# Mamba stage: the sum over the states of the first channel half moves to TensorE, the second half's products to GpSimd

## The edit

TensorE adds the first half's 16 products in PSUM banks 4 and 5 by identity matmuls, after `u * D` (`accumulate`); the gate reads them there. For the second half GpSimd makes the product and the sum, but for n = 10, 11 and 12, where VectorE still makes the product. Preparation of the next batch keeps to banks 6 and 7, and ScalarE's turns at emptying them move to fit.

```diff
--- before.py
+++ after.py
@@ -1673,7 +1673,7 @@
 
 S_SEMS = ["var1", "rstd1", "var2", "rstd2", "xn2", "xnT_ps", "xnT", "pad", "taps", "conv_ps", "conv", "u", "ud", "z_ps", "z",
           "low_ps", "low", "c_stored", "c_row0", "c_row1", "bT_ps", "bT", "delta_ps", "abs", "relu", "soft", "delta", "du", "duT_ps", "duT", "scaled", "da",
-          "drive", "scan", "prod", "y_sum", "gated", "y_ps", "x_new"]
+          "drive", "scan", "prod", "summed", "y_sum", "gated", "y_ps", "x_new"]
 NSTATE = 16
 PREP = 6
 Y_ROWS_AT, GATHERED_AT = 13571, 16384
@@ -1688,13 +1688,39 @@
     return [(b, n) for b in range(k.B) for n in range(NSTATE)]
 
 
-def gate_bank(w):
-    return (6, 4)[w]
+DVE_BOTH = (10, 11, 12)
+
+
+def products_of_dve(N):
+
+    b, n = N // NSTATE, N % NSTATE
+    return N + 1 + len(DVE_BOTH) * b + sum(1 for m in DVE_BOTH if m <= n)
+
+
+def sums_of_pool(N):
+
+    b, n = N // NSTATE, N % NSTATE
+    return 2 * (N + 1) - len(DVE_BOTH) * b - sum(1 for m in DVE_BOTH if m <= n)
+
+
+def conv_bank(q, c, g):
+    return 6 + g if q else 4 + 2 * c + g
+
+
+def gate_bank(q, w):
+    return 6 if q else (6, 4)[w]
 
 
 def rates_bank(q):
-
-    return 4 if q else 0
+    return 6 if q else 0
+
+
+def delta_bank(q, c):
+    return 6 if q else 4 + 2 * c
+
+
+def input_bank(q, pair):
+    return 6 + pair % 2 if q else 4 + pair
 
 
 def pe_mamba(nc, k, pe, sm, moe):
@@ -1717,7 +1743,7 @@
         bank_reader[6], bank_reader[7] = ("xnT", 2 * q + 1), ("xnT", 2 * q + 2)
 
     def convolve(q, c, g):
-        bank = 4 + 2 * c + g
+        bank = conv_bank(q, c, g)
         take_banks(bank)
         if c == 0 and g == 0:
             pe.wait_ge(sm["xnT"], 2 * q + 2)
@@ -1729,7 +1755,7 @@
         bank_reader[bank] = ("conv", 4 * q + 2 * c + g + 1)
 
     def gate_input(q, w):
-        at = gate_bank(w)
+        at = gate_bank(q, w)
         take_banks(at, at + 1)
         for g in range(2):
             mm = nc.tensor.matmul(k.ps[:, at + g, :], k.WinT[:, (2 + w) * P:(3 + w) * P],
@@ -1761,7 +1787,7 @@
             bank_reader[at] = ("bT", q + 1)
 
     def delta(q, c):
-        at = 4 + 2 * c
+        at = delta_bank(q, c)
         take_banks(at, at + 1)
         pe.wait_ge(sm["low"], q + 1)
         for g in range(2):
@@ -1771,10 +1797,10 @@
         bank_reader[at] = bank_reader[at + 1] = ("relu", 2 * q + c + 1)
 
     def input_to_tokens(q, r):
-        take_banks(4 + 2 * r, 5 + 2 * r)
+        take_banks(input_bank(q, 2 * r), input_bank(q, 2 * r + 1))
         pe.wait_ge(sm["du"], 2 * q + 2)
         for t in range(4 * r, 4 * r + 4):
-            bank = 4 + t // 2
+            bank = input_bank(q, t // 2)
             for c in range(2):
                 mm = nc.tensor.transpose(k.ps[:, bank, (t % 2) * 256 + c * P:(t % 2) * 256 + (c + 1) * P],
                                          k.soft[:, c, t * P:(t + 1) * P], k.ident[:])
@@ -1805,6 +1831,20 @@
             mm = nc.tensor.matmul(k.ps[:, 2 * c + t // 4, (t % 4) * P:(t % 4 + 1) * P],
                                   k.duT[:, 8 * (b % 2) + t, c * P:(c + 1) * P], k.diag[N % 2][:, t, :], start=True, stop=True)
         mm.then_inc(sm["drive"], 1)
+
+    def accumulate(N):
+        b, n = N // NSTATE, N % NSTATE
+        if n == 0:
+            take_banks(4, 5)
+            pe.wait_ge(sm["ud"], 2 * b + 1)
+            for g in range(2):
+                nc.tensor.matmul(k.ps[:, 4 + g, :], k.ident[:], half(k.y_sum[b % 2][:, 0, :], g), start=True, stop=False)
+            bank_reader[4] = bank_reader[5] = ("gated", 2 * b + 1)
+        pe.wait_ge(sm["prod"], products_of_dve(N) - (n in DVE_BOTH))
+        for g in range(2):
+            mm = nc.tensor.matmul(k.ps[:, 4 + g, :], k.ident[:], half(k.h[:, 2 * (n % 2), :], g), start=False,
+                                  stop=(n == NSTATE - 1))
+        mm.then_inc(sm["summed"], 1)
 
     tokens(0)
     for c in range(2):
@@ -1829,6 +1869,7 @@
         if N + 1 < len(steps):
             drive(N + 1, 0)
             drive(N + 1, 1)
+        accumulate(N)
         if n == 2 and b >= 1:
             results(b - 1)
         if q < k.B:
@@ -1868,7 +1909,7 @@
             act.wait_ge(sm["low_ps"], q)
             act.wait_ge(sm["bT_ps"], q)
             act.wait_ge(sm["du"], 2 * q)
-        nc.scalar.activation(half(k.u[:, c, :], g), k.ps[:, 4 + 2 * c + g, :], ACT.Identity, bias=k.conv_w[:, c, 4:5])\
+        nc.scalar.activation(half(k.u[:, c, :], g), k.ps[:, conv_bank(q, c, g), :], ACT.Identity, bias=k.conv_w[:, c, 4:5])\
             .then_inc(sm["conv"], 1)
 
     def activate(q):
@@ -1896,14 +1937,15 @@
         act.wait_ge(sm["z_ps"], 2 * q + w + 1)
         if q >= 2:
             act.wait_ge(sm["y_ps"], 2 * (q - 1))
-        at = gate_bank(w)
+        at = gate_bank(q, w)
         nc.scalar.activation(k.z[q % 2][:, w, :], both(k.ps[:, at:at + 2, :]), ACT.Silu).then_inc(sm["z"], 1)
 
     def take_delta(q, c):
         act.wait_ge(sm["delta_ps"], 2 * q + c + 1)
         if q >= 1:
             act.wait_ge(sm["duT_ps"], 4 * q)
-        delta_ps = both(k.ps[:, 4 + 2 * c:6 + 2 * c, :])
+        at = delta_bank(q, c)
+        delta_ps = both(k.ps[:, at:at + 2, :])
         nc.scalar.activation(k.soft[:, c, :], delta_ps, ACT.Abs, bias=k.s_cols[:, 2 + c:3 + c])\
             .then_inc(sm["abs"], 1)
         nc.scalar.activation(k.delta[q % 2][:, c, :], delta_ps, ACT.Relu,
@@ -1921,7 +1963,8 @@
         for g in range(2):
             act.wait_ge(sm["duT_ps"], 4 * q + 2 * r + g + 1)
             at = 8 * (q % 2) + 4 * r + 2 * g
-            nc.scalar.activation(both(k.duT[:, at:at + 2, :]), k.ps[:, 4 + 2 * r + g, :], ACT.Copy).then_inc(sm["duT"], 1)
+            nc.scalar.activation(both(k.duT[:, at:at + 2, :]), k.ps[:, input_bank(q, 2 * r + g), :], ACT.Copy)\
+                .then_inc(sm["duT"], 1)
 
     def decay(N):
         b, n = N // NSTATE, N % NSTATE
@@ -1972,12 +2015,13 @@
         if q < k.B:
             if n == 1:
                 take_tokens(q)
-            if n in (2, 3, 5, 6):
-                at = (2, 3, 5, 6).index(n)
-                take_convolved(q, at // 2, at % 2)
+            if n in (2, 5):
+                take_convolved(q, n // 3, 0)
+                take_convolved(q, n // 3, 1)
+            if n == 6:
+                take_gate(q, 0)
+                activate(q)
             if n == 7:
-                activate(q)
-                take_gate(q, 0)
                 take_gate(q, 1)
             if n == 8:
                 take_low(q)
@@ -1998,12 +2042,15 @@
 
 def dve_mamba(nc, k, dve, ch, sm, moe):
 
-    def gate(b):
-        dve.wait_ge(sm["y_sum"], 32 * (b + 1))
+    def gate(b, c):
         dve.wait_ge(sm["z"], 2 * b + 2)
-        for c in range(2):
-            z = k.z[b % 2][:, c, :]
-            nc.vector.tensor_tensor(z, z, k.y_sum[b % 2][:, c, :], ALU.mult).then_inc(sm["gated"], 1)
+        z = k.z[b % 2][:, c, :]
+        if c == 0:
+            dve.wait_ge(sm["summed"], NSTATE * (b + 1))
+            nc.vector.tensor_tensor(z, z, both(k.ps[:, 4:6, :]), ALU.mult).then_inc(sm["gated"], 1)
+        else:
+            dve.wait_ge(sm["y_sum"], sums_of_pool(NSTATE * (b + 1) - 1))
+            nc.vector.tensor_tensor(z, z, k.y_sum[b % 2][:, 1, :], ALU.mult).then_inc(sm["gated"], 1)
 
     def add_results(b):
         for g in range(2):
@@ -2030,12 +2077,14 @@
         for c in range(2):
             dve.wait_ge(sm["da"], N * 2 + c + 1)
             dve.wait_ge(sm["drive"], N * 2 + c + 1)
-            if N >= 2:
-                dve.wait_ge(sm["y_sum"], N * 2 - 3 + c)
+            if N >= 2 and c == 0:
+                dve.wait_ge(sm["summed"], N - 1)
+            if N >= 2 and c == 1:
+                dve.wait_ge(sm["y_sum"], sums_of_pool(N - 2))
             nc.vector.tensor_tensor_scan(k.h[:, 2 * (n % 2) + c, :], k.da[:, 2 * (n % 2) + c, :], both(k.ps[:, 2 * c:2 * c + 2, :]),
                                          0.0, ALU.mult, ALU.add).then_inc(sm["scan"], 1)
-        if n == 0 and b >= 1:
-            gate(b - 1)
+        if n in (0, 1) and b >= 1:
+            gate(b - 1, n)
         if n == 3 and b >= 1:
             add_results(b - 1)
         if n == 12 and b + 1 < k.B:
@@ -2043,11 +2092,12 @@
         if 1 <= n <= 13 and b + 2 < k.B:
             norm_piece(b + 2, n - 1)
         dve.wait_ge(sm["c_row%d" % (N % 2)], 16 * (N // 2 + 1))
-        for c in range(2):
+        for c in range(2 if n in DVE_BOTH else 1):
             dve.wait_ge(sm["scan"], N * 2 + c + 1)
             h = k.h[:, 2 * (n % 2) + c, :]
             nc.vector.tensor_tensor(h, h, k.c_rows[N % 2], ALU.mult).then_inc(sm["prod"], 1)
-    gate(k.B - 1)
+    gate(k.B - 1, 0)
+    gate(k.B - 1, 1)
     add_results(k.B - 1)
     dve.wait_ge(sm["x_new"], 2 * k.B)
 
@@ -2065,7 +2115,8 @@
         if N == 1:
             sp.wait_ge(moe["combined"], 8)
         if N >= 2:
-            sp.wait_ge(sm["prod"], 2 * (N - 1))
+            sp.wait_ge(sm["prod"], products_of_dve(N - 2))
+            sp.wait_ge(sm["y_sum"], sums_of_pool(N - 2) - 1)
```

(19 more changed lines are left out.)

## The program it belongs to

```python
u = jax.nn.silu(jnp.swapaxes(xc, 1, 2))                 # after the causal convolution
dt_low, Bc, Cc = jnp.split(u @ W_xproj.T, [DT_RANK, DT_RANK + D_STATE], axis=-1)
delta = jax.nn.softplus(dt_low @ W_dt.T + b_dt)
A = -jnp.exp(A_log)
def step(h, inp):
    dt, bt, ct, ut = inp
    dA = jnp.exp(dt[..., None] * A)
    h = dA * h + (dt * ut)[..., None] * bt[:, None, :]
    y = jnp.einsum('bdn,bn->bd', h, ct)
    return (h, y)
y = ys + u * D_param
y = y * jax.nn.silu(z)
return resid + y @ W_out.T
```

## Where the time went without the edit

| what | value |
|---|---|
| time, median of 3 | 3020.56 us |
| profiled execution: time, span | 3026.59 us, 3024.5 us |
| mean granted TensorE clock of the span | 0.942 |
| first and last scan begin at | 1838.4 us, 2323.8 us |
| idle of VectorE before scans, ended by TensorE's drive | 21.7 us, once |
| the same, ended by ScalarE's decay | 18.6 us in 3 stretches |

### Its profile

How to read it: one execution, slowest core, us unless ns; L and a number is a source line. 1 busy time by engine, 2 the same in 40 slices (tenths; PEclk the granted TensorE clock), 3 DMA queues, 4 the chain that set the end, 5 groups by cost and what they waited for, 6 DMA issues and landing times.

```text
span 3024.5 us, 54384 instructions
## 1 busy us (share of the span) xinstructions
PE 2621.5 (87%) x20224; PEld 1704.4 (56%) x20224; DVE 2024.6 (67%) x4632; ACT 1698.9 (56%) x3282; POOL 903.9 (30%) x931
## 2 busy tenths in 40 slices
PE   7999999999999999579997658787875969999979
PEld 4666766676676667564446536666764632333325
DVE  5666566656656664268883346999998868887845
ACT  4776566666666665241212227777864436677762
POOL 1000012001100110452224455767876212322220
PEclk9999999999999999799998778898988979999999
DMA  5000000000000001120002121121221540110000
GB/s 185 2 2 2 2 6 6 2 1 6 6 2 2 8 3 44 41 67 10 9 9 62 48 56 42 64 70 64 71 70 56 200 140 2 58 36 24 2 2 29
DMA packets 79941, 114.22 MB, mean 38 GB/s; under 512 B 10109, under 2 KB 48172, under 8 KB 79680
## 3 DMA queue, kind: packets, MB, share of 16 engines
q1 hardware_dynamic: 71488, 97.07, 9.8%
q0 software_dynamic: 8192, 13.67, 1.6%
HBM read 77.66 MB, written 35.78 MB: 38 GB/s over the span
## 4 chain that ended last, share of the span: by engine, by line
PE 26%; issue 13%; POOL 9%; DVE 5%; another core or an unknown queue 4%; ACT 3%; DMA 1%; SPq 0%; POOLq 0%; ACTq 0%; DVEq 0%
POOL arena L2097 7%; PE ps L2326 4%; PE ps L1205 3%; PE ps L1399 3%; PE ps L2297 2%; PE ps L2284 2%; ACT arena L2406 2%; PE ps L2288 2%; PE ps L1408 1%; PE ps L699 1%; PE ps L688 1%; PE ps L1196 1%; DVE Wqkv L2447 1%; POOL arena L996 1%
## 5 line engine op out<-in xcount | busy, mean ns | idle before, releaser
L400 ACT ACTIVATE arena<-arena 128x640 f32<-128x640 f32 (+7 forms) x512 | 393.3, 770 | 177.0 <-DVE arena L502 173.1
L502 DVE CUSTOM_DVE_ANT_0 arena<-ps,causal 128x512 f32<-128x512 f32 (+3 forms) x512 | 282.4, 588 | 293.3 <-PE ps L278 255.8
L387 ACT ACTIVATE arena<-ps 128x512 f32<-128x512 f32 (+1 forms) x640 | 334.8, 548 | 211.4 <-PE ps L291 192.0
L2447 DVE TENSOR_REDUCE Wqkv<-ps 128x2 f32<-128x1024 f32 (+2 forms) x320 | 345.2, 1113 | 88.0 <-PE ps L2288 60.6
L291 PE MATMUL ps<-ident,arena 128*128 128x128 f32 x2304 | 345.0, 282 | 35.1 <-ACT arena L400 18.0
L2097 POOL TENSOR_TENSOR arena<-arena,W 128x1024 f32<-128x1024 f32 x128 | 332.7, 2620 | 137.0 <-DVE W L2049 137.0
L1805 PE MATMUL ps<-rope,arena 128*128 128x128 f32 x2048 | 283.5, 301 | 97.7 <-ACT rope L1944 50.4
L2406 ACT ACTIVATE arena<-ps 128x1024 f32<-128x1024 f32 (+1 forms) x320 | 291.9, 939 | 134.0 <-PE ps L2297 131.0
L580 POOL COPY arena<-arena 128x512 f32<-128x512 f32 x64 | 39.4, 616 | 1018.1 <-DVE arena L526 628.0
L1805 PEld LDWEIGHTS ps<-rope,arena 128*128 128x128 f32 x2048 | 268.6, 213 | 128.1 <-issue 72.3
L291 PEld LDWEIGHTS ps<-ident,arena 128*128 128x128 f32 x2304 | 251.1, 141 | 155.1 <-issue 95.3
(11 more groups left out here) (265 smaller groups left out, 4263.8 us busy)
## 6 DMA issues: line engine op xcount, KB each, us to landing
select<-c_rows SPq DMA_DIRECT2D x64, 512.0 KB, 3.6
arena<-q_dram SPq DMA_DIRECT2D x4, 2048.0 KB, 8.9
arena<-k_dram SPq DMA_DIRECT2D x4, 2048.0 KB, 14.0
q_dram<-arena SPq DMA_DIRECT2D x24, 256.0 KB, 3.7
k_dram<-arena SPq DMA_DIRECT2D x24, 256.0 KB, 3.7
arena<-slots_in SPq DMA_DIRECT2D x8, 640.0 KB, 6.8
slots_out<-arena SPq DMA_DIRECT2D x8, 640.0 KB, 4.4
slots_in<-select SPq DMA_DIRECT2D x4, 640.0 KB, 6.5
```

Source lines behind the costliest of these rows:

```text
L387: nc.scalar.activation(k.probT[:, n % 2, b0 * P:(b0 + nb) * P], k.ps[:, 4 + m % 2, 0:nb * P], ACT.Copy)\
L400: nc.scalar.activation(k.prob[:, i % 2, h, 0:w], k.prob[:, i % 2, h, 0:w], ACT.Exp, bias=k.neg_max[:, i % 2, h:h + 1], scale=-1.0, accum_o ...
L502: ins = nc.vector.tensor_tensor_reduce(k.prob[:, i % 2, h, 512 * g:512 * g + w], k.ps[:, banks[h], 0:w], k.causal[:, first:first + w], 1.0 ...
L2447: nc.vector.tensor_reduce(k.least[:, g, As[0]:As[-1] + 1, i % 4, c, :], k.ps[:, 2 * slot:2 * slot + 2, 0:len(As) * w].rearrange("p h (a w) ...
```

## Timing with the edit

Slower: a run takes 0.83% more time than it did.

The changed kernel took 3052.3 us (median of 10 runs) beside 3024.96 us of the kernel before in the same sessions: ratio 1.0083, 95% interval 1.0064 to 1.0102. It is slower, by about 25 us, and above the range that was given. The profiled execution shows it too: a span of 3043.8 us after 3024.5 us.

What follows compares the result with a forecast made beforehand. VectorE was taken to set the pace before the change, TensorE while the next batch is prepared after it. Terms summed to 28 us gained and 16 lost, net 12, so 3009 us, range 2988 to 3032.

Steps and rivals of the forecast that it cites:

- 28 us of gain and 16 us of loss: Whole kernel: 28 us gained in light steps and the last batch, 16 lost in preparing batches, net 12 us.
- VectorE sets the pace before: State steps before the change: two scans of 2.27 us and two products of 1.25 us, about 7.0 us on VectorE.
- 13 products of 16 leave VectorE, 63 us: Second-half products: 13 of 16 move off VectorE, 0.99 us saved a step, 63 us in all.
- TensorE takes over while the next batch is prepared: Preparing batches, n = 0 to 10: TensorE needs 8.5 us against VectorE's 7; some 8 us lost in all.
- A round of 8.5 us: TensorE's step at n = 0 to 9 of preparing batches: 5.5 us with the new sum plus about 3 for preparation.
- Two banks and ScalarE's turns, 2 to 3 us a batch: Preparing batches: ScalarE's long turns, added through the shared two banks, cost 2 to 3 us a batch more.
- n = 11 to 15 gain 12 to 15 us: Late steps of preparing batches: 1 us gained a step, 12 to 15 in all, partly eaten at TensorE's half clock.
- The last batch gains 16 us: Last batch, which prepares nothing: steps fall from 7.0 to about 6.0 us, 16 us gained.
- The way to a slower time, TensorE at half clock: Each batch: 10 us a step for some 15 us, adding 25 us or more, about 3030 us; chance of slower 0.28.

## Afterwards

### Why the prediction was wrong

The changed kernel is slower because the first half's sum makes TensorE set the pace while a batch is prepared, and because the time that GpSimd's products were to save is lost again where they begin together with VectorE's. Each half was shown by a run. With the two-bank preparation alone the kernel took 1.0017 of before (1.0000 to 1.0034); with the sum on TensorE added and VectorE still making every product, 1.0084 (1.0051 to 1.0118), as slow as the changed kernel with 1.0083 (1.0064 to 1.0102). With the summing matmuls of the changed kernel cut to 64 of 512 columns it gives back about 26 us of the 3052. One wait that puts GpSimd's product behind VectorE's gives back about 20 us. With both the kernel takes 0.9913 of before (0.9887 to 0.9939).

28 us of gain and 16 us of loss were forecast; in the traces of the 64 steps 18.3 us of gain and 39.7 us of loss came. The larger miss is the loss in the first eleven steps of the batches that prepare another one.

- **VectorE sets the pace before: right.** Quiet steps took 6.6 us, filled by two scans of 2.27 us and two products, without idle time.
- **13 products of 16 leave VectorE, 63 us: the count is right, the saving is wrong.** The products that stayed were priced at the old 1.25 us, and GpSimd, rightly found to have time to spare, was given no cost for what it does to VectorE. The products that stayed average 1.60 us, and 16 writes of the normalization 1.34 us in place of 0.36, because GpSimd's product is released by the same scan that VectorE's own product follows. In the traces whichever of the two begins first runs at its own speed (1.19 us on VectorE, 2.36 on GpSimd), and the other is held (up to 3.4 us on VectorE, mostly 3.25 us on GpSimd). VectorE's products fell by 34 us, not 63, and the 32 writes rose by 12 together. Before, each of GpSimd's sums was released by the end of VectorE's product, and by an estimate the conflict cost VectorE's products at most 7 us (128 times the mean of 1251 ns less the least of 1193). The Trainium skill, "SBUF — State Buffer", section "SBUF: two separate sides", says that VectorE and GpSimd share a pair of ports as an exclusive lock, taken whole by whichever instruction starts first, and that a VectorE instruction with two SBUF inputs falls under it against a GpSimd instruction that reads SBUF. The traces agree: the products are held to the end of GpSimd's (2261.25 us, then 1.1 us more), the scans with one input in PSUM stay at 2287 ns or less.
- **TensorE takes over while the next batch is prepared: right in mechanism and in the step, and the term of the sum that failed most.** A round of 8.5 us was forecast for the convolving steps and 8.73 us came, 1.72 us of it the new sum. But n = 0 to 10 of the three batches were put at some 8 us of loss in all, and 2 to 3 us a batch more for ScalarE, about 16; they lost 12.4, 12.9 and 14.5, together 39.7 us. With the narrow sum they lost 20.7 us, with GpSimd's product put behind 28.2, and with both 5.0, so nearly all of it is TensorE's time for the sum and GpSimd's early product. Two links were missing in the forecast. The summing matmuls stand in order behind VectorE's product, so that each held product also stops TensorE (22.7 us of waits for it; 6.4 with GpSimd's product put behind). And ScalarE, in order too, waits for TensorE's convolutions (66.2 us in 12 waits, before 10.9), and the decays of the next step come late: scans waited 40.6 us for them, before 18.6. The two-bank preparation with ScalarE's moved turns makes most of the first figure (47.1 us with it alone) and hardly any of the second (19.6 us); it took the sum on TensorE too for the scans to wait (40.2 us with VectorE making all products). In the batch that prepares but normalizes nothing, putting GpSimd behind changed nothing, 130.9 us for 130.7, and the narrow sum gave 122.7: there TensorE's load sets the pace.
- **Two banks and ScalarE's turns, 2 to 3 us a batch: too much for two batches of three.** Alone they cost a ratio of 1.0017 (1.0000 to 1.0034), some 5 us in all, and in the trace of that kernel the three batches changed by -1.1, -0.2 and +2.8 us. The 2.8 us lie at n = 6 and 7, from 6.7 to 8.3 and 8.2 us. In the changed kernel these two steps take 10.5 and 8.2 us in the same batch: all of the rise at n = 7 and 1.6 of 3.8 us at n = 6 come with the banks and turns alone.
- **n = 11 to 15 gain 12 to 15 us: nearly right in size,** 11.2 us (3.3, 2.8 and 5.1), but partly by luck. With the sum on TensorE and VectorE making every product, these steps still gained 5.8 us, nearly all at n = 12 (11.4 to 9.6 us in batch 0). There GpSimd has one sum to make in place of two, and two of VectorE's writes that were held for 2.11 and 2.15 us take 1.67 and 0.34.
- **The last batch gains 16 us: less than half of it came,** 7.1 us. Quiet steps fell from 6.6 to 5.5 us, where 7.0 to 6.0 had been forecast, about the same gain. n = 1 and n = 3 rose by 2.2 us each, with VectorE's products at 3.37 us behind GpSimd's product and 3.06 us behind GpSimd's sum; the wait that puts GpSimd's product behind brought the batch to 96.6 us.
- **The way to a slower time, TensorE at half clock: not what happened.** A slower time had been given a chance of 0.28, for this reason. But the granted clock of the profiled span rose from 0.942 to 0.953, that of the 64 steps from 0.90 to 0.97, and it read 1.00 from 2100 to 2200 us, while TensorE had fewer gaps. Its price does not come out of its own figures either: 15 us in each of three batches hold 4.5 steps of 10 us, 1.5 us over the 8.5 of a convolving step and 4 over the 6.0 of a quiet one, which is 7 to 18 us and not 25; and 25 us on top of 3009 would be 3034, not 3030.

### What to carry to other kernels

Before work moves from VectorE to GpSimd, look at what releases both: two elementwise instructions with all their inputs in SBUF that the same event started ran one after the other here, and such a saving has to be priced with the wait in it; a wait that lets the shorter one go first gave 20 us here. Build the two moves apart: here the sum on TensorE alone already cost all that the kernel lost. Before work moves to an engine with idle time, add it step by step where that engine is fullest, not over the stage: TensorE had gaps in the light steps and none in the convolving ones. An in-order engine that takes on a consumer's role (here TensorE summing VectorE's products) passes each of the producer's delays on to all who wait for it.

### What the hardware showed that was not expected

VectorE's writes of 128x128 with scalars read by pointer (L1084), with one SBUF tensor as input, are held by GpSimd as well: four of them took 4.95 us beside GpSimd's product (2.37 us from 2021.71) and sum (2.00 us from 2024.16), and 1.09 us at the same step of another batch with GpSimd's product put later.

```profile
2021.55 4.95 DVE L1084 TENSOR_SCALAR XN<-X,mv,rstd 128x128 f32<-128x128 f32 x4
```

That line is from the timeline of the changed kernel; the one below is from the timeline of the kernel in which GpSimd waits for VectorE's product.

```profile
1874.20 1.09 DVE L1084 TENSOR_SCALAR XN<-X,mv,rstd 128x128 f32<-128x128 f32 x4
```

These writes have one tensor input in SBUF, not two. The Trainium skill, "SBUF — State Buffer", section "Who interferes with whom", counts `tensor_scalar` among the instructions that can run in a mode which takes the shared ports; the two lines above agree with that, though no run here changed the mode itself.
